# A decoder layer on eight cores: vectors packed behind wq1, contiguous x and feed-forward weights, wk1 loaded before wf1, both q groups before the first k group

## What was changed

The host lays the vectors out behind the rows of wq1, so that one load brings both; x is handed over as (T, B, C) and the feed-forward weights in four parts, so that each partition reads one contiguous stretch per load. On the queue wk1 goes ahead of the first quarter of wf1. On TensorE the second q1 group goes ahead of the first k1 group. The waits for the vectors become waits for wq1.

```diff
-        ('keep', 0, 14), ('xTa',), ('xTv',), ('q1', 0), ('mT',), ('k1', 1), ('q1', 1), ('k1', 0), ('ff1', 7), ('max1', 0), ('ff1', 3), ('ff1', 6),
+        ('keep', 0, 14), ('xTa',), ('xTv',), ('q1', 0), ('mT',), ('q1', 1), ('k1', 1), ('k1', 0), ('ff1', 7), ('max1', 0), ('ff1', 3), ('ff1', 6),
...
-        ('load', 'x'), ('load', 'wq1'), ('load', 'vecs'), ('load', 'wf1_3'), ('load', 'wk1'), ('load', 'wv1'), ('load', 'src1'), ('load', 'wf1_2'),
+        ('load', 'x'), ('load', 'wq1'), ('load', 'wk1'), ('load', 'wf1_3'), ('load', 'wv1'), ('load', 'src1'), ('load', 'wf1_2'),
...
-        wq1_sb = sb("wq1_sb", [P, KT, C])
+        wq1v_sb = sb("wq1v_sb", [P, KT * C + 6 * KT + FT + 1])
+        wq1_sb = wq1v_sb[:, 0:KT * C].rearrange("p (k c) -> p k c", k=KT)
+        vecs = wq1v_sb[:, KT * C:]
...
-        wf1_sb = sb("wf1_sb", [P, KT, FT * P])
+        wf1_sb = sb("wf1_sb", [P, FF_PARTS, KT, FT * P // FF_PARTS])
...
-            loads = {"x": (tb[:, :, :], x.rearrange("b t c -> t b c")), "vecs": (vecs[:, :], vm),
+            loads = {"x": (tb[:, :, :], x), "wq1": (wq1v_sb[:, :], wq1v),
...
-                loads[f"wf1_{n}"] = (wf1_sb[:, :, c], wf1[:, :, c])
-                loads[f"wf2_{n}"] = (wf2_sb[:, f, :], wf2[:, f, :])
+                loads[f"wf1_{n}"] = (wf1_sb[:, n, :, :], wf1[n:n + 1, :, :, :].rearrange("a p k c -> (a p) k c"))
+                loads[f"wf2_{n}"] = (wf2_sb[:, f, :], wf2[n:n + 1, :, :, :].rearrange("a p f c -> (a p) f c"))
...
-                    act.wait_ge(s_load["vecs"], 16)
+                    act.wait_ge(s_load["wq1"], 16)
...
-                    over_k([(s_read["act"], upto(s_read["act"], ("xTa",))), (s_read["dve"], upto(s_read["dve"], ("xTv",)))], bank[:, 0:NT], lambda k: wf1_sb[:, k, c], lambda k: xT3[:, k, :]).then_inc(s_full, 1)
+                    over_k([(s_read["act"], upto(s_read["act"], ("xTa",))), (s_read["dve"], upto(s_read["dve"], ("xTv",)))], bank[:, 0:NT], lambda k: wf1_sb[:, part, k, c], lambda k: xT3[:, k, :]).then_inc(s_full, 1)
...
+def in_parts(w, axis):
+
+    parts = np.split(w, FF_PARTS, axis=axis)
+    return np.stack(parts)
...
-        given = {"x": x[rows], "src": ctx[rows], "vm": np.concatenate(columns + [pad], axis=1)}
+        wq1 = by_tile(wqkv[:, 0:C]).reshape(P, -1)
+        given = {"x": x[rows].transpose(1, 0, 2), "src": ctx[rows], "wq1v": np.concatenate([wq1] + columns + [pad], axis=1)}
```

More of the change, by code:

```diff
@@ L1 @@
 from contextlib import ExitStack
+import numpy as np
 import concourse.bass as bass
@@ L116, in held, with layer_kernel @@
         return instruction
-def layer_kernel(nc, x, src, vm, wq1, wk1, wv1, wk2, wv2, wq2, wps, wpe, wf1, wf2, row_bias, out):
-    B, T, C = x.shape
+def layer_kernel(nc, x, src, wq1v, wk1, wv1, wk2, wv2, wq2, wps, wpe, wf1, wf2, row_bias, out):
+    T, B, C = x.shape
     S = src.shape[1]
@@ L123, in layer_kernel @@
     HD = C // H
-    FT = wf1.shape[2] // P
+    FT = wf1.shape[0] * wf1.shape[3] // P
     NT = B * T
@@ L167, in layer_kernel @@
         wpe_sb = sb("wpe_sb", [P, KT, C])
-        wf1_sb = sb("wf1_sb", [P, KT, FT * P])
+        wf1_sb = sb("wf1_sb", [P, FF_PARTS, KT, FT * P // FF_PARTS])
         wf2_sb = sb("wf2_sb", [P, FT, C])
-        vecs = sb("vecs", [P, 6 * KT + FT + 1])
         gain = [[vecs[:, n * KT + k:n * KT + k + 1] for k in range(KT)] for n in range(3)]
@@ L308, in _ @@
             sp = Arrivals(sp)
-            loads = {"x": (tb[:, :, :], x.rearrange("b t c -> t b c")), "vecs": (vecs[:, :], vm),
+            loads = {"x": (tb[:, :, :], x), "wq1": (wq1v_sb[:, :], wq1v),
                      "rowb": (rowb[:, :, :], row_bias.rearrange("a c -> (a c)").rearrange("(a n) -> a n", a=1).broadcast_to([T, 3 * C])),
-                     "wq1": (wq1_sb[:, :, :], wq1), "wk1": (wk1_sb[:, :, :], wk1), "wv1": (wv1_sb[:, :, :], wv1), "wk2": (wk2_sb[:, :, :], wk2),
+                     "wk1": (wk1_sb[:, :, :], wk1), "wv1": (wv1_sb[:, :, :], wv1), "wk2": (wk2_sb[:, :, :], wk2),
                      "wv2": (wv2_sb[:, :, :], wv2), "wq2": (wq2_sb[:, :, :], wq2), "wps": (wps_sb[:, :, :], wps), "wpe": (wpe_sb[:, :, :], wpe)}
@@ L314, in _ @@
                 f = slice(n * FT // FF_PARTS, (n + 1) * FT // FF_PARTS)
-                c = slice(f.start * P, f.stop * P)
-                loads[f"wf1_{n}"] = (wf1_sb[:, :, c], wf1[:, :, c])
-                loads[f"wf2_{n}"] = (wf2_sb[:, f, :], wf2[:, f, :])
+                loads[f"wf1_{n}"] = (wf1_sb[:, n, :, :], wf1[n:n + 1, :, :, :].rearrange("a p k c -> (a p) k c"))
+                loads[f"wf2_{n}"] = (wf2_sb[:, f, :], wf2[n:n + 1, :, :, :].rearrange("a p f c -> (a p) f c"))
             for s in sp_od.steps:
@@ L478, in _ @@
                     V.tensor_copy(identb[0:T, :], ident[0:T, 0:T]).then_inc(s_init, 1)
-                    dve.wait_ge(s_load["vecs"], 16)
+                    dve.wait_ge(s_load["wq1"], 16)
                     V.tensor_scalar(pad[:, :], mask8[:, 0:BG], MASKED, None, ALU.mult).then_inc(s_init, 1)
@@ L627, in _ @@
                 elif kind == "ff1":
-                    c = slice(s[1] * P, (s[1] + 1) * P)
-                    pe.wait_ge(s_load[f"wf1_{s[1] * FF_PARTS // FT}"], 16)
-                    over_k([(s_read["act"], upto(s_read["act"], ("xTa",))), (s_read["dve"], upto(s_read["dve"], ("xTv",)))], bank[:, 0:NT], lambda k: wf1_sb[:, k, c], lambda k: xT3[:, k, :]).then_inc(s_full, 1)
+                    part, at = divmod(s[1] * P, FT * P // FF_PARTS)
+                    c = slice(at, at + P)
+                    pe.wait_ge(s_load[f"wf1_{part}"], 16)
+                    over_k([(s_read["act"], upto(s_read["act"], ("xTa",))), (s_read["dve"], upto(s_read["dve"], ("xTv",)))], bank[:, 0:NT], lambda k: wf1_sb[:, part, k, c], lambda k: xT3[:, k, :]).then_inc(s_full, 1)
                 elif kind == "sT":
@@ L789 @@
 def kernel(**inputs):
-    import numpy as np
     from concourse.bass_utils import run_bass_kernel_spmd
@@ L798 @@
     shared = {
-        "wq1": by_tile(wqkv[:, 0:C]), "wk1": by_tile(wqkv[:, C:2 * C]),
+        "wk1": by_tile(wqkv[:, C:2 * C]),
         "wv1": by_tile(wqkv[:, 2 * C:]), "wk2": by_tile(wkv[:, 0:C]), "wv2": by_tile(wkv[:, C:]),
         "wq2": by_tile(a["ed_wq"]), "wps": by_head(a["sa_wproj"]), "wpe": by_head(a["ed_wproj"]),
-        "wf1": by_tile(a["ff_w1"]), "wf2": by_tile(a["ff_w2"]),
+        "wf1": in_parts(by_tile(a["ff_w1"]), 2), "wf2": in_parts(by_tile(a["ff_w2"]), 1),
         "row_bias": np.stack([a["sa_bproj"], a["ed_bproj"], a["ff_b2"]]),
@@ L815 @@
     args = [nc.dram_tensor(n, v.shape, mybir.dt.from_np(v.dtype), kind="ExternalInput").ap() for n, v in in_maps[0].items()]
-    out = nc.dram_tensor("out", in_maps[0]["x"].shape, F32, kind="ExternalOutput").ap()
+    out = nc.dram_tensor("out", x[0:BG].shape, F32, kind="ExternalOutput").ap()
     layer_kernel(nc, *args, out)
```

## The computation

```python
x = _layernorm(tgt, ln1_g, ln1_b)
q, k, v = (_heads(t) for t in jnp.split(x @ sa_wqkv, 3, axis=-1))
wei = jnp.einsum('bhtd,bhsd->bhts', q, k) * scale          # causal and padding masks
sa_out = _merge(softmax(wei) @ v) @ sa_wproj + sa_bproj
result = tgt + sa_out
xq = _layernorm(result, ln2_g, ln2_b)
xs = _layernorm(src, ln2_g, ln2_b)
k2, v2 = (_heads(t) for t in jnp.split(xs @ ed_wkv, 2, axis=-1))
q2 = _heads(xq @ ed_wq)
ed_out = _merge(softmax(q2 @ k2.T * scale) @ v2) @ ed_wproj + ed_bproj
result = result + ed_out
h = relu(_layernorm(tgt, ln3_g, ln3_b) @ ff_w1 + ff_b1)
result = result + (h @ ff_w2 + ff_b2)
```

## The kernel as it stood

| what | us |
|---|---|
| three timed runs | 85.24, 94.03, 92.69 |
| their median | 92.69 |
| span of the profiled execution, slowest core (1) | 84.7 |
| spans of the other cores | 80.2 to 83.5 |
| TensorE busy on core 1 | 77.0 (91%) |
| DMA busy, most of it before 28 us | 26.6% of 16 engines' span |

### Its profile

The page is one execution under the profiler, slowest core; times in us unless marked ns, Lnnn a source line. Parts: engine busy times, 40 slices in busy tenths (PEclk is TensorE's granted clock), DMA queues, the critical chain, the costliest instruction groups (busy, mean ns, idle before and its releaser), DMA issues.

```text
span 84.7 us, 1922 instructions; the slowest of 8 cores (80.2 to 84.7 us)
## 1 busy us (share of the span) xinstructions
PE 77.0 (91%) x767; PEld 52.1 (62%) x767; DVE 50.2 (59%) x127; ACT 35.9 (42%) x61; POOL 10.4 (12%) x23
## 2 busy tenths in 40 slices
PE   1997479999999889999999999999999999999960
PEld 0336368879896588577546466556444676679620
DVE  4378401829696993479889697090779420264760
ACT  1503515128799968830023030916240277548000
POOL 5850000030004800200020000000000002000030
PEclk9999955589999999999999999999999999999999
DMA  0848999998786100000000000000000000000003
GB/s 0 232 67 202 272 184 239 210 310 270 118 260 226 40 0 8 0 0 0 0 8 0 0 0 0 4 0 0 0 8 0 0 0 8 0 0 8 0 21 88
DMA packets 3900, 5.89 MB, mean 70 GB/s; under 512 B 522, under 2 KB 1994, under 8 KB 3892
## 3 DMA queue, kind: packets, MB, share of 16 engines
q1 hardware_dynamic: 3892, 5.78, 26.6%
HBM read 5.55 MB, written 0.23 MB: 68 GB/s over the span
## 4 chain that ended last, share of the span: by engine, by line
PE 70%; DVE 11%; DMA 9%; SPq 2%; issue 1%; POOL 1%; POOLq 1%; DVEq 0%
PE misc L589 36%; PE xb L700 11%; DMA wk_sb<-wk 9%; PE pvb L745 7%; PE xb L720 5%; DVE xs L458 3%; DVE negm L526 2%; PE xb L680 2%; PE misc L766 2%; SPq L328 2%; PE xb L713 2%; PE misc L634 1%; DVE stats L444 1%; DVE negm L533 1%; POOL rstd L355 1%
## 5 line engine op out<-in xcount | busy, mean ns | idle before, releaser
L432 ACT ACTIVATE prob<-xb 125x896 f32<-125x896 f32 (+1 forms) x16 | 13.8, 915 | 13.9 <-PE xb L720 13.6
L533 DVE TENSOR_REDUCE negm<-xb 112x2 f32<-112x750 f32 x16 | 14.3, 934 | 7.0 <-PE xb L700 6.8
L700 PE MATMUL xb<-k2t,q2z 32*112 32x375 f32 x64 | 9.9, 518 | 0.2
L589 PE MATMUL misc<-wf_sb,hT 128*112 128x256 f32 x32 | 8.6, 392 | 0.0
L355 POOL TENSOR_TENSOR rstd<-veps,mhalf 112x1 f32<-112x1 f32 (+1 forms) x6 | 4.0, 675 | 34.5 <-DVE veps L451 34.5
L589 PE MATMUL misc<-xT,wf_sb 128*128 128x224 f32 x32 | 8.0, 387 | 0.0
L745 PE MATMUL pvb<-prob,v 125*17 125x112 f32 (+1 forms) x256 | 7.6, 260 | 0.0
L745 PEld LDWEIGHTS pvb<-prob,v 125*17 125x17 f32 (+1 forms) x256 | 5.6, 97 | 1.8 <-issue 1.2
L589 PEld LDWEIGHTS misc<-xT,wf_sb 128*128 128x128 f32 x32 | 6.4, 208 | 0.5
L570 DVE TENSOR_TENSOR fa<-misc,fa 112x256 f32<-112x256 f32 x6 | 2.5, 423 | 7.0 <-PE misc L589 6.9
L589 PE MATMUL misc<-wv_sb,xsT 128*125 128x256 f32 x24 | 6.6, 396 | 0.0
(11 more groups left out here) (90 smaller groups left out, 109.8 us busy)
## 6 DMA issues: line engine op xcount, KB each, us to landing
wf_sb<-wf SPq DMA_DIRECT2D x8, 256.0 KB, 8.9
xs<-src SPq DMA_DIRECT2D x2, 336.0 KB
wq_sb<-wq SPq DMA_DIRECT2D x2, 256.0 KB, 6.2
wk_sb<-wk SPq DMA_DIRECT2D x2, 256.0 KB, 9.1
wv_sb<-wv SPq DMA_DIRECT2D x2, 256.0 KB, 9.0
rowb<-row_bias SPq DMA_DIRECT2D x1, 336.0 KB, 10.3
wps_sb<-wps SPq DMA_DIRECT2D x1, 256.0 KB, 9.1
wpe_sb<-wpe SPq DMA_DIRECT2D x1, 256.0 KB, 10.1
```

Source lines behind the costliest of these rows:

```text
L432: i = A(prob[0:n, slot_of(s, jp), :, :], xb[0:n, 2 * jp:2 * jp + 2, 0:MP * T], ACT.Exp, scale=SCALE)
L533: i = V.tensor_reduce(negm[:, BG + b, m * PR + par, 2 * jp:2 * jp + 2], xb[0:T, 2 * jp:2 * jp + 2, 0:S], axis=AX_X, op=ALU.max, negate=True)
L589: i = M(dst, lhs(k), rhs(k), start=(k == 0), stop=(k == n - 1))
L700: i = M(xb[0:T, j, 0:S], q2z[b][rows, m, par, :], k2t[b][rows, m, :], start=True, stop=True)
```

## Expected

TensorE's wait for wk1 and the half clock behind it were taken to bound the slowest core: span 84.7 - 3.1 - 0.4 = 81.2 us, plus 0.5 us over the span, given as 81.8 us; range 80.3 to 84.6 us.

## Timing with the edit

The kernel now needs 3.6% less time.

The changed kernel took 82.22 us (median of 4 runs, 81.89 to 82.45). The ratio is 0.9636, 95% interval 0.9565 to 0.9707: faster.

A forecast was written before the change was run, and what follows sets the result against it.

The forecast's parts named there:

- The time and its direction: Whole kernel: 81.8 us, 80.3 to 84.6 us in 8 of 10 cases; chance 0.66 for faster by over 2%.
- What bounds the front of the kernel: Front, core 1: TensorE idles 1.8 us until wk1 lands, then runs at half clock; 3.1 us lost against core 2.
- Which part gives the gain: Front: second q1 group (about 0.9 us) fills the idle stretch, wk1 goes one load earlier; longer rows shorten the queue a little.
- The landing of wk1: Load queue: sent one 256 KB load earlier, about 1 us, wk1 should land near 10 us instead of 11.1 us.
- The wait that was to stay: Next load, wf1, before the ff1 groups: core 2 waits 1.09 us; only 0.4 us is taken off.
- The strongest way to the other side: At the later wf1 load: idle time moves there, grows to about 2 us, clock drops; about 85.5 us; no separate chance given.

## Afterwards

### Why the prediction was right on the time and wrong on the reason

**The time and its direction: right.** 81.8 us was forecast, against 85.24 us before; 82.22 us was measured (ratio 0.9636). That the number came out so near is in part luck. The slowest span was put at 81.2 us and is 80.4 us. The time was put 0.5 us above the span, as before the change (81.2 and 0.5 make 81.7, not 81.8), and stood 1.5 us above it (81.89 us for the profiled execution). And the gain came from another part of the change than the one it was given to.

**What bounds the front of the kernel: right.** It was read that TensorE waited for wk1, the weight of the first k1 group, and ran at half clock behind the wait, at a cost of 3.1 us on core 1 against core 2. After the change that wait is 0 (1.83 us before), the granted clock of core 1 from 9 to 17 us is 1.00, and the pair of ff1 groups behind the first scores starts 4.7 us sooner (13.70 instead of 18.42 us). On every core the front is now quick, and the spans went from 80.2 to 84.7 us to 80.0 to 80.4 us.

**Which part gives the gain: wrong, and this is the step that failed.** The forecast gave the gain to the two orders, a q1 group moved into the idle stretch and wk1 sent one load sooner, and gave the layouts next to nothing ("shorten the queue a little"), without a reason. The runs show the reverse. With both orders changed and no layout no core waited for wk1 any more, as forecast, but TensorE then stopped at later loads and the kernel took 85.61 us in its fastest execution, with the kernel before beside it at 86.79 to 87.39 us. With the layouts alone and both orders as before it took 82.50 us, ratio 0.9483 (0.9405 to 0.9561). With the layout of the feed-forward weights alone it took 82.44 us, ratio 0.9515 (0.9409 to 0.9622).

**The main cause** is that the quarters of wf1 are now read from contiguous stretches of HBM instead of at a pitch of 8 KB per partition. With contiguous quarters and the old 1 KB packets, 3900 of them as before, the kernel took 82.52 to 82.94 us, ratio 0.9693 (0.9457 to 0.9929); with 2 KB packets at the old pitch it took 83.71 to 84.84 us, ratio 0.9874 (0.9652 to 1.0095). wk1, which queues behind the first quarter, landed 4.8 to 6.5 us after its issue in the one and 6.0 to 7.9 us in the other, 6.5 to 8.0 us before. The loads further down came sooner too: the load of the row biases was issued at 12.4 to 16.5 us before, at 13.5 to 17.2 us with the queue's order changed and no layout, and at 9.8 to 11.9 us in all four kernels with contiguous wf1 quarters. Two things stay open: wf2's quarters were contiguous in the one kernel and not in the other, so a part of the difference in time may be theirs, and why the read at the pitch is slower was not shown.

**The landing of wk1: mis-sized.** One 256 KB load less ahead of it was priced at about 1 us, by 243 to 263 GB/s, so that wk1 would land near 10 us. It lands at 7.1 us on core 1. The move by itself explains that: with both orders changed and no layout wk1 landed at 7.2 us on that core instead of 11.1 us, 3.9 us for one load. The rate was not what was off, as core 1 moved 286 and 249 GB/s in the same two windows (7 to 11 us) after the change. What was off is the price by bytes: the load that went behind wk1 was the strided quarter of wf1.

**The wait that was to stay: wrong.** A wait of about 0.7 us for wf1 was to remain (1.09 us before on core 2, 0.4 us taken off). It is 0 in the profile after. Only the layouts and the orders together end it in these profiles: with the feed-forward layout alone seven cores still waited for wf1, 0.2 to 1.0 us, with all layouts and the old orders four cores, 0.4 to 0.6 us, and with the orders alone core 1 waited 2.85 us. The time doesn't show it, at 82.44, 82.50 and 82.22 us with the change whole.

**The strongest way to the other side was real, but only without the layout.** The forecast named the case that the idle time moves to the wf1 load, grows to 2 us and drops the clock there, at 85.5 us. With both orders and no layout that happened: in the profiled execution TensorE on core 1 idled 2.85 us for wf1 and the clock then fell to 0.50, and the fastest execution took 85.61 us. That it meets the 85.5 us is chance: the kernel before took 86.79 to 87.39 us beside it, so it was still over 1 us quicker, where 85.5 us stood for no gain. The layout is what kept the whole change from it.

**A wait that the forecast did not have.** TensorE also stops near 25 to 29 us when the row biases land late, since VectorE must add them before it frees a PSUM bank. With only TensorE's order changed this held the slowest core 3.29 us; with only wk1 sent sooner it held three cores 2.0 to 2.8 us, and their clock fell to 0.50 or 0.51 behind it. In the profile of the changed kernel no core waits there for it.

**Why the orders add nothing on top.** The changed kernel (82.22 us) and the layouts alone (82.50 us) lie within 0.3 us of each other, though they were not run side by side on one chip. A lead at the front is partly given back: on core 4 the second set of scores started 0.92 us sooner than before (20.99 instead of 21.91 us), and the output projection behind it only 0.20 us sooner (27.48 instead of 27.68 us), since TensorE then waits 0.54 us for VectorE's normalised rows. TensorE on core 4 after, the waiting row and that projection:

```profile
25.15 0.54 PE L637 MATMUL misc<-ident,xs 125*128 125x125 f32 x3 [0.54 <-DVE xs L460]
...
27.48 1.07 PE L769 MATMUL misc<-wps_sb,aT 128*112 128x256 f32 x4
```

That core's span moved from 80.2 to 80.1 us. It had kept its clock before the change, so quicker loads had little to give there; the gain is that of the cores that had waited longer, above all of the two that had lost their clock (83.5 and 84.7 us before, 80.2 and 80.1 us after).

### What to carry to other kernels

When an early wait ends with a load, look at what queues ahead of and behind that load and how it is read, not only at the order: a strided read of one weight quarter held up the load behind it by 1.0 to 1.8 us on average, and reordering only moved the wait to the strided load itself and to loads further down the queue. Try having the host lay every piece that is one load out as one contiguous stretch of HBM. Follow each wait to the load that ends it, also where the trace names another engine as releaser: here VectorE stood for the row biases. And don't price a moved load by its bytes and a mean rate alone, when the load that it passes is strided: 1 us was forecast for it and 3.9 us measured.

### What the runs showed of the hardware

- The address pattern of the read mattered more than the packet size: 3900 packets with contiguous wf1 quarters gave 82.52 to 82.94 us, 3388 packets at the 8 KB pitch (of wf1 and wf2) 83.71 to 84.84 us.
- Equal idle time did not have equal effect on the clock. In the kernel before, core 1 idled 1.8 us for wk1 and fell to the 1.2 GHz level, while cores 3 and 5 idled 1.9 us and core 6 2.0 us and kept 1.00 in the stretch behind it; with only TensorE's order changed core 7 idled 2.6 us and kept it. What tells them apart is open. With the waits shortened the drops became rare: in nine runs of the kernel before, beside the experiments, 2 to 7 of 8 cores had a mean clock below 0.985; in 15 of 16 runs of the changed kernel and the kernels with contiguous wf1 quarters, none had. The sixteenth took 84.94 us with one core at 0.976.
- The issue of the first wf1 load took 0.63 us on SyncE with two 1 KB pieces per partition and 0.43 us with one of 2 KB.
